# VectorE's residual additions and row statistics placed between the links of scale chains, at the end of the mixing stage of a graph and expert kernel

## The diff under test

The class `Chain` gets a list of pieces, `meanwhile`. A link now marks its instruction, issues the next piece of the list if there is one, and only then waits. The additions of pair 2 are cut into six pieces (for each of two groups: the addition, two row statistics, two row statistics) and given to chain 3, from its third link on. The additions of pair 3 are cut likewise and given to chain 4, from its ninth link on. The other chains have an empty list, and no instruction is added or dropped.

```diff
@@ -57,6 +57,7 @@
 
     def __init__(self, eng, sem, turn=0, per_turn=0):
         self.eng, self.sem, self.base, self.n = eng, sem, turn * per_turn, 0
+        self.meanwhile = []
 
     def mark(self, ins):
         self.n += 1
@@ -67,6 +68,8 @@
 
     def link(self, ins):
         self.mark(ins)
+        if self.meanwhile:
+            self.meanwhile.pop(0)()
         self.wait()
 
 
@@ -917,19 +920,41 @@
                         dve.wait_ge(x2_ready, g + 1)
                         measure(x1, g, X_ROWS[i]).then_inc(x2_measured, 1)
 
-                def scale(n, outputs, sums):
+                def rows_added(i):
+                    pieces = []
+                    for g in (2 * i, 2 * i + 1):
+                        def add(g=g):
+                            dve.wait_ge(z_scaled, g + 1)
+                            dve.wait_ge(beta_added, g + 1)
+                            nc.vector.tensor_tensor(group_of(x1, g), group_of(xn, g), group_of(x1, g), ALU.add).then_inc(x2_ready, 1)
+
+                        def measured(s, g=g):
+                            if s == 0:
+                                dve.wait_ge(x2_ready, g + 1)
+                            for n in (s, s + 1):
+                                ins = nc.vector.bn_stats(stats[:, X_ROWS[i] * PAIR + g % 2 * SUB + n, :], x1[:, g * SUB + n, :])
+                            if s:
+                                ins.then_inc(x2_measured, 1)
+
+                        pieces += [add, lambda m=measured: m(0), lambda m=measured: m(2)]
+                    return pieces
+
+                def scale(n, outputs, sums, meanwhile=()):
                     dve.wait_ge(z_measured, 2 * outputs)
                     if sums:
                         dve.wait_ge(x2_measured, 2 * sums)
                     tiles = slice(PAIR * sum(CHAINS[:n]), PAIR * sum(CHAINS[:n + 1]))
                     m, v, y, s0, s1 = (ap[:, tiles] for ap in (mean2, var2, rstd2, t0, t1))
                     pc = Chain(dve, pair_chain, n, STEPS)
+                    pc.meanwhile = list(meanwhile)
                     row_statistics(nc, pc, stats[:, tiles, :], m, v, s0, s1)
                     pc.link(nc.vector.tensor_scalar(v, v, LN_EPS, None, ALU.add))
                     inverse_root(nc, pc, y, v, s0, s1)
                     assert pc.n == STEPS
                     nc.vector.scalar_tensor_tensor(out=shift2[:, tiles], in0=m, scalar=-1.0, in1=y, op0=ALU.mult, op1=ALU.mult)\
                         .then_inc(norm_ready, 1)
+                    for rest_ in pc.meanwhile:
+                        rest_()
 
                 normalize(BY_DVE)
                 for g in range(2, GROUPS):
@@ -947,10 +972,9 @@
                 scale(2, 3, 2)
                 add_outputs(6)
                 add_outputs(7)
-                scale(3, 4, 2)
-                add_rows(2)
-                scale(4, 4, 3)
-                add_rows(3)
+                nothing = lambda: None
+                scale(3, 4, 2, [nothing] * 2 + rows_added(2))
+                scale(4, 4, 3, [nothing] * 8 + rows_added(3))
                 scale(5, 4, 4)
                 dve.wait_ge(norm_ready, 6)
                 for g in range(BY_ACT, GROUPS):
```

## The program it belongs to

```python
x = x + L0_gnn(layernorm(x), adj)          # attention over the graph
x = x + L0_ffn(layernorm(x))               # block 2, below
x = x + L1_gnn(layernorm(x), adj)          # block 3, its start below
x = x + L1_ffn(layernorm(x))               # eight experts, two for each row

# block 2: two of eight experts for all rows, then
out = sum_of_two(w_n * (gelu(xf @ W1[n] + b1[n]) @ W2[n] + b2[n]))
out = (z - mean(z)) * rsqrt(var(z) + 1e-5) * gamma + beta      # z = out + xf

# block 3, of inp = layernorm(x): what every node gives
h = tanh(inp @ W + b)
e = (h @ a)[:, 0]
valid = sum(h, axis=1) != 0
# then a softmax over neighbours of e, times inp @ W
```

## Baseline

| | before |
|---|---|
| median of three executions | 826.75 us (826.59 to 828.81) |
| the profiled execution, its own time | 825.25 us |
| span of the profiled execution | 822.5 us |
| busy: TensorE, VectorE, ScalarE, GpSimd | 720.6, 577.0, 509.7, 180.5 us |
| mean granted TensorE clock | 0.955 |
| the stretch that the diff touches | from 517.5 to about 544 us of the span |

### Its profile

How to read it: one execution, slowest core, us unless ns; L and a number is a source line. 1 busy time by engine, 2 the same in 40 slices (tenths; PEclk the granted TensorE clock), 3 DMA queues, 4 the chain that set the end, 5 groups by cost and what they waited for, 6 DMA issues and landing times. The chain is left out here.

```text
span 822.5 us, 11641 instructions
## 1 busy us (share of the span) xinstructions
PE 720.6 (88%) x3481; PEld 422.5 (51%) x3481; DVE 577.0 (70%) x1722; ACT 509.7 (62%) x774; POOL 180.5 (22%) x216
## 2 busy tenths in 40 slices
PE   1847999999999999999994799759999999879992
PEld 1643444444444444444442599534544566668871
DVE  7885667878787877878787558965667555554546
ACT  1736888888888888888883787831323433434330
POOL 2340000000000000000000434200445466556570
PEclk9979999999999999999998799879999999979996
DMA  4206999989997878878780300031002122124008
GB/s 134 78 0 188 304 295 249 288 255 294 261 271 235 235 241 256 248 218 258 226 231 19 123 1 2 0 88 41 28 27 71 55 71 74 39 76 115 24 27 281
DMA packets 97933, 121.91 MB, mean 148 GB/s; under 512 B 8510, under 2 KB 76355, under 8 KB 97616
## 3 DMA queue, kind: packets, MB, share of 16 engines
q1 hardware_dynamic: 93840, 113.72, 47.6%
q0 software_dynamic: 4032, 7.47, 2.8%
HBM read 87.47 MB, written 34.60 MB: 148 GB/s over the span
## 5 line engine op out<-in xcount | busy, mean ns | idle before, releaser
L562 DVE SCALAR_TENSOR_TENSOR probs<-adj,probs 128x1024 f32<-128x1024 int32 x128 | 156.7, 1224 | 77.9 <-ACT probs L535 68.6
L485 PE MATMUL ps<-x,qT 128*128 128x512 f16 x768 | 188.0, 382 | 3.2 <-PEq L203 3.2
L535 ACT ACTIVATE probs<-ps 128x1024 f32<-128x1024 f32 x128 | 130.9, 1023 | 51.1 <-PE ps L485 51.1
L546 ACT ACTIVATE mask<-probs 128x1024 fp8e4<-128x1024 f32 x128 | 134.0, 1047 | 0.0
L497 PE MATMUL ps<-probs,v 128*128 128x512 f32 x256 | 130.7, 592 | 0.0
L1462 PE MATMUL ps<-mask,parts 128*128 128x512 fp8e4 x512 | 119.3, 384 | 8.8 <-DVE parts L1829 8.8
L485 PEld LDWEIGHTS ps<-x,qT 128*128 128x128 f16 x768 | 75.4, 98 | 94.8 <-issue 5.6
L568 DVE TENSOR_TENSOR p_lo<-probs,p_hi 128x512 f16<-128x512 f32 x128 | 87.5, 684 | 0.1
L785 POOL MEMSET hT<- 128x128 f32 x1 | 0.2, 204 | 379.3 <-POOLq L438 379.3
L1462 PEld LDWEIGHTS ps<-mask,parts 128*128 128x128 f16 x512 | 50.0, 100 | 61.3 <-DVE parts L1829 8.9
L543 ACT ACTIVATE p_hi<-probs 128x512 f16<-128x512 f32 x128 | 79.6, 622 | 2.1 <-DVE probs L562 2.1
(11 more groups left out here) (303 smaller groups left out, 1027.1 us busy)
## 6 DMA issues: line engine op xcount, KB each, us to landing
adj<-in_adj SPq DMA_DIRECT2D x128, 512.0 KB, 4.5
sorted_rows_spill<-blank SPq DMA_DIRECT2D x32, 528.0 KB
sorted_rows_spill<-blank SPq DMA_DIRECT2D x14, 330.0 KB
mask<-sorted_rows_spill SPq DMA_DIRECT2D x35, 132.0 KB, 2.3
mask<-mixed_spill SPq DMA_DIRECT2D x7, 512.0 KB, 7.1
mask<-in_x SPq DMA_DIRECT2D x4, 512.0 KB, 6.2
feat_spill<-mask SPq DMA_DIRECT2D x8, 256.0 KB, 2.0
x_feat<-in_x SPq DMA_DIRECT2D x8, 256.0 KB, 4.2
```

The lines of the kernel that those rows point to most:

```text
L485: ins = nc.tensor.matmul(out, qT[:, q_half, j], kT[:, c, k_half * GROUP:(k_half + 1) * GROUP], start=(n == 0), stop=(n == 2))
L535: nc.scalar.activation(probs[:, k % RING, :], ps[:, b:b + 2, :].rearrange("p b n -> p (b n)"), ACT.Exp, scale=1.0 / QK_SCALE ** 2).then_in ...
L546: nc.scalar.activation(mask[:, k * W:(k + 1) * W], probs[:, k % RING, :], ACT.Sign, saturate=False).then_inc(mask_kept, 1)
L562: nc.vector.scalar_tensor_tensor(out=probs[:, k % RING, :], in0=adj[:, k % LOADS, :], scalar=0.0, in1=probs[:, k % RING, :], op0=ALU.is_gt ...
```

## A guess before measuring

The prediction took a chain over three engines, not VectorE's busy time, as the bound. A 2.2 us later start less 0.2 us gave +2.0; with part perhaps returned by the clock it took +1.3, so 828.1 us, range 826.4 to 829.8.

## Measured

New time over old: 1.0023, so close to no change.

The changed kernel takes 828.36 us as the median of 34 executions, the kernel before 826.52 us of as many. The ratio is 1.0023 with a 95% interval from 1.0017 to 1.0029, so the change costs 1.4 to 2.4 us, about 1.9. It is slower, by less than 0.3%.

A forecast was written before the change was run, and what follows sets the result against it.

The forecast's parts named there:

- the path: Chain 3's later end moves ScalarE's normalization of pair 3, the tanh of pair 0 and TensorE's scores by 2.2 us.
- The step on the hidden waits: VectorE's links: about 0.1 us hidden at each of six, some 0.7 to 0.9 us for each pair of groups.
- the 1 to 2 us forecast: VectorE's last chain: waits removed at the links let it end 1 to 2 us earlier.
- the rival way: If TensorE did not need the tanh and the last chain set the end, its 1 to 2 us gained gives 825.2 us.
- The sum of +2.0 us: The stage: normalization, tanh and scores 2.2 us later, less 0.2 us TensorE no longer waits for VectorE at the end.
- the delay halves: TensorE's clock: if it still rises at 533, 5 us are low instead of 7.3, and the delay becomes about 1 us.
- chain 4, the call `scale(4, ...)`, ends about 1.3 us late, covered by slack: Gamma products of pair 3 on GpSimd slip, so chain 4 ends about 1.3 us late, which ScalarE's slack covers.

## Looking back

### Why the prediction was right, and where it was off

The prediction was 828.1 us with a range from 826.4 to 829.8; the kernel takes 828.36. The direction and the path were right. That the number came so near is in part luck: the forecast was +1.3 us on a median of 826.75 us from three executions, the measured change is about +1.9 us on 826.52 us, and the two differences offset each other.

**The main cause.** The six pieces stand ahead of the last instruction of chain 3, the call `scale(3, ...)`, and ScalarE waits for that instruction with the normalization of the last pair, behind which stands the tanh that releases TensorE's first scores. ScalarE had been ready only 0.1 us before that instruction ended, so nothing absorbed a delay. Chain 3 ended 2.09 us later, TensorE's idle time before the scores grew from 3.23 to 5.32 us, and the stage from a fixed instruction of chain 3 to the last copy of the scores took 28.02 us instead of 26.02. With the pieces in chain 3 alone the kernel took 828.77 us beside 826.78 for the kernel before (ratio 1.0024, 1.0013 to 1.0034), the same loss as with the whole change. With only half of these pieces ahead of the end the scores started 1.05 us late and the kernel lost about 1.2 us (ratio 1.0015, 1.0005 to 1.0025).

**The step on the hidden waits held.** The prediction took about 0.1 us at each link, 0.7 to 0.9 us for each pair of groups. Behind chain 3 the six pieces had taken VectorE 3.20 us; inside it they make it 2.09 us longer, so 1.1 us was saved: 0.7 us at the six links, as forecast, and 0.4 us of waits that the pieces themselves had on each other's results. By the end of the last chain, `scale(5, ...)`, VectorE is 0.9 us ahead of the kernel before (its last instruction starts 16.67 us after the fixed instruction of chain 3, where it was 17.55 us), slightly less than the 1 to 2 us forecast. It is no gain: VectorE, done with its normalization, then idles 3.20 us for TensorE. So the rival way, by which the last chain sets the end and the kernel comes out at 825.2 us, did not open.

**The sum of +2.0 us came out, with other terms.** Forecast were 2.2 us for the late start of the scores, less 0.2 us that TensorE waits for VectorE at the end. The two traces show 2.09 us of late start, 0.45 us less at the transposes of the last pair, and 0.37 us more for TensorE's work from its first scores to these transposes (11.69 us instead of 11.32): 2.0 us.

**The step that was off: "the delay halves".** The prediction asked what follows if the clock still rises at a fixed moment, 533 us: a later start would leave 5 us at the low level instead of 7.3, and so it went from +2.0 to +1.3. In the changed kernel's trace the clock rose at 536.0, 7.65 us after TensorE's start, where before it rose 7.2 us after. In the whole stage the low stretch grew from 6.8 to 10.2 us, 2.6 us of it while TensorE still stood idle. The clock gave nothing back. TensorE worked 7.65 us at the low level instead of 6.8, which fits the 0.37 us that its work took longer. The measured loss, 1.4 to 2.4 us, fits the sum without that term and not the +1.3. With half the pieces the profiled execution did show some of it (a start 1.05 us later, the work up to the last transposes 0.24 us shorter), so it differs from one execution to the next and can't be counted on.

**A smaller step: chain 4, the call `scale(4, ...)`, ends about 1.3 us late, covered by slack.** It ended 2.2 us late. It started 1.1 us earlier than before and its own six pieces made it 2.1 us longer, as in the kernel with these pieces alone; the rest is that two of its small instructions, not one, were held for 1.2 us each beside GpSimd's gamma products. ScalarE's normalization of pair 2 then ended only 0.1 us before TensorE was ready for it. The claim that this costs nothing held in the changed kernel, but only because the first delay was as long: with the pieces in chain 4 alone and chain 3 as before, the kernel took 830.94 us, ratio 1.0057. Two delays of about 2.1 us ran beside each other and cost 2 us together.

### What to carry to other kernels

An engine's idle slots between dependent instructions are free only for work that nobody waits behind. Before moving work forward into them, look at who is waiting for the end of the chain, and subtract the slots filled from the work put in: here work that had taken 3.2 us hid 1.1 us of waits, and another engine waited for all the rest. When a delay is undone in part, look for a second one of the same length beside it: with only the first of the two delays undone the kernel was slower still (830.94 us against 828.36). And where an idle stretch of TensorE is to be shortened, look at whether it becomes shorter or only falls into pieces.

### What the runs showed of the hardware

**TensorE's clock stayed low through a stretch of work with gaps.** With the tanh put ahead of the normalization in the otherwise unchanged kernel, the scores of pair 0 ran at full clock 3.3 us earlier, but gaps of 2.19, 1.47 and 0.43 us followed between pieces of work; the granted clock was at 0.50 for 17.1 us of the stage instead of 6.8, 16 score matmuls took 3.41 us instead of 1.84 and four projection matmuls 3.76 instead of 1.96, and the kernel took 831.05 us beside 826.78. The gaps are not all of it. In that trace the clock rose only at 543.3, though TensorE had been busy without a gap since 534.5. With the pieces in chain 3 added it fell again at about 535.4, though TensorE had idled only 0.28 us since 527.9. What in the kind of work did that isn't shown. The Trainium skill, "TensorE: Matmul & The Clock Gate", section "What's actually happening", says that the throttled state is the default and that activity releases it; the first of these traces agrees in that the clock fell after TensorE had stood idle and rose while it was busy, and the fall at 535.4 in the second, in nearly unbroken work, isn't accounted for by it.

**Small VectorE instructions are held beside GpSimd's products.** A `tensor_scalar` on 128x8 numbers, 0.17 us alone, took 1.19 us before the change, and in the changed kernel two `tensor_tensor` on 128x8 numbers took 1.20 and 1.24 us, each while GpSimd multiplied 128x512 numbers by gamma; before the change, four row statistics kept their 0.87 us under such a product. The timeline of GpSimd in the changed kernel:

```profile
526.28 1.26 POOL L797 TENSOR_TENSOR xn<-xn,gamma 128x512 f32<-128x512 f32 x1 [6.63 <-ACT xn L1082]
527.82 1.58 POOL L797 TENSOR_TENSOR xn<-xn,gamma 128x512 f32<-128x512 f32 x1 [0.28 <-ACT xn L1082]
```

The held instructions, started at 526.36 and 528.18, ended at 527.56 and 529.42, each at the end of a product. The second product started while VectorE's addition of 527.57 ran and took 1.58 us instead of 1.26. The Trainium skill, "SBUF — State Buffer", section "SBUF: two separate sides", says that VectorE and GpSimd share a pair of ports as an exclusive lock. Whoever starts first keeps it for its whole instruction, and VectorE needs it for instructions in a two-port mode or, against a GpSimd instruction that reads SBUF, with two SBUF inputs. The trace agrees for the two `tensor_tensor`, which have two SBUF inputs, and for the longer product. The `tensor_scalar` has one input, and the trace doesn't show in which mode it ran.

**A wait on its own result costs VectorE about 0.1 us here.** Dependent instructions on 128x8 numbers start 0.20 us after each other, and one without a wait 0.08 to 0.09 us after. With a piece of other work in each of six such waits of chain 3, 0.7 us was saved at them.
